# ScalarE's order around the similarity functions, and the cross-attention aggregate as one fp32 matmul instead of two rounded parts

### Which function is being tuned?

```python
x = x + attention(layernorm(x), w_qkv, w_o)            # 16 heads of 64
# cross attention: X = layernorm(x), C = ctx (2 x 512 x 128)
sim     = sigmoid(sim_beta + sim_alpha * einsum('bkd,btd->bkt', C, X))
max_idx = argmax(sim, axis=1)                          # the best context row of each token
mask    = one_hot(max_idx, K, axis=1)
agg     = einsum('bkt,btd->bkd', sim * mask, X) + C    # the aggregate
out_k   = agg / (sum(mask, axis=-1, keepdims=True) + 1.0)
x = x + (X + einsum('bkt,bkd->btd', sim, out_k))
x = x + experts(layernorm(x))                          # 8 experts, the best 2 of each token weighted
```

### What does the change do?

ScalarE copies a unit's turned probabilities between the two similarity exponentials in step 11, and ahead of the second tanh in step 12. GpSimd makes the second offset behind the second normalising of step 11. The aggregate takes mask and weighted tokens in fp32, with one matmul per piece instead of two, and VectorE no longer makes the two parts. The scale and offset of the similarity functions are computed on GpSimd in step 8 instead of on VectorE in step 7.

```diff
-        mask = sb("mask", [P, QT, K], F32R)
+        mask = sb("mask", [P, QT, K])
-        xm = sb("xm", [P, QT, D])
-        xmhi = sb("xmhi", [P, QT, D + 2], F32R)
-        xmlo = sb("xmlo", [P, QT, D], F32R)
+        xm = sb("xm", [P, QT, D + 2])
...
@@ GpSimd
+            def scale_and_offset():
+                pool.wait_ge(ld_ab, 32)
+                nc.gpsimd.tensor_scalar(nab[:, 0:2], ab[:, :], -1.0, None, ALU.mult)
+                nc.gpsimd.tensor_scalar(nab[:, 2:4], ab[:, :], 0.5, None, ALU.mult).then_inc(const_ready, 1)
...
             for i in range(STEPS):
+                if i == 8:
+                    scale_and_offset()
...
                 if i == 11:
                     offset_exponential(0)
-                    offset_exponential(1)
                 if i == 12:
                     sigmoid(0)
                 normalise(2 * i + 1)
+                if i == 11:
+                    offset_exponential(1)
...
@@ ScalarE
                 if i == 11:
                     sim_exponential(0)
-                    sim_exponential(1)
+                if i >= 1:
+                    copy_turned(2 * i - 2)
                 if i == 12:
                     simT_tanh(1)
-                if i >= 1:
-                    copy_turned(2 * i - 2)
                 if i == 16:
                     router_tanh(0)
                 if i < STEPS:
                     exponentials(2 * i + 1)
                 if i >= 1:
                     copy_turned(2 * i - 1)
+                if i == 11:
+                    sim_exponential(1)
...
@@ TensorE, aggregate
                         m = mask[:, g, c * P:(c + 1) * P]
-                        nc.tensor.matmul(bank_cross[c2][:, at:at + D + 2], m, xmhi[:, g], start=(g == 0), stop=False)
-                        last = nc.tensor.matmul(bank_cross[c2][:, at:at + D], m, xmlo[:, g], start=False, stop=(g == QT - 1))
+                        last = nc.tensor.matmul(bank_cross[c2][:, at:at + D + 2], m, xm[:, g], start=(g == 0),
+                                                stop=(g == QT - 1))
...
@@ VectorE, weight_token
-                s = done(nc.vector.tensor_scalar(xm[:, g], xn[:, t], smax[:, t:t + 1], -1.0, ALU.mult, ALU.mult))
-                after(s)
-                after(done(nc.vector.tensor_copy(xmhi[:, g, 0:D], xm[:, g])))
-                nc.vector.tensor_tensor(xmlo[:, g], xm[:, g], xmhi[:, g, 0:D].bitcast(F32), ALU.subtract).then_inc(xm_ready, 1)
+                nc.vector.tensor_scalar(xm[:, g, 0:D], xn[:, t], smax[:, t:t + 1], -1.0, ALU.mult, ALU.mult)\
+                    .then_inc(xm_ready, 1)
...
-            def scale_and_offset():
...
-            nc.vector.tensor_copy(xmhi[:, :, D:D + 2], ones[:, :].unsqueeze(1).to_broadcast([P, QT, 2])).then_inc(ones_ready, 1)
+            nc.vector.tensor_copy(xm[:, :, D:D + 2], ones[:, :].unsqueeze(1).to_broadcast([P, QT, 2])).then_inc(ones_ready, 1)
...
                 if i == 7:
                     copy_b1()
-                    scale_and_offset()
```

More of the change, by code:

```diff
@@ L980, in copy_wgtT @@
                 nc.vector.tensor_copy(wgtT[:, b * S:(b + 1) * S], bank_x[0:E, 0:S]).then_inc(wgtT_ready, 1)
-            def scale_and_offset():
-                dve.wait_ge(ld_ab, 32)
-                nc.vector.tensor_scalar(nab[:, 0:2], ab[:, :], -1.0, None, ALU.mult)
-                nc.vector.tensor_scalar(nab[:, 2:4], ab[:, :], 0.5, None, ALU.mult).then_inc(const_ready, 1)
             def copy_context(b):
```

### What does the profiler show before the change?

One profiled execution on the slowest core, in us unless ns is written; L12 is line 12 of the kernel. 1 busy time (PEld: TensorE's weight loads), 2 busy tenths in 40 slices (PEclk: granted clock), 3 DMA queues, 4 the chain that ended last, 5 costly groups with the idle time before them and its releaser, 6 DMA issues.

```text
span 158.4 us, 3251 instructions
## 1 busy us (share of the span) xinstructions
PE 152.7 (96%) x1127; PEld 125.0 (79%) x1127; DVE 90.3 (57%) x272; ACT 87.2 (55%) x246; POOL 62.0 (39%) x110
## 2 busy tenths in 40 slices
PE   6999999999999999988999999999999999999994
PEld 6856676666778777456687978979999999999993
DVE  1467667667774377779885554548944535141113
ACT  3016776655676268668735729469733543435530
POOL 1526977878875255356936400106510100000000
PEclk9999999999999999999999999999999999999999
DMA  4999422199000000000000000000000001000001
GB/s 121 236 269 352 89 70 66 20 287 299 1 0 0 4 0 0 0 0 4 2 0 4 0 2 0 4 0 0 0 4 0 0 4 33 0 0 6 0 0 33
DMA packets 15503, 7.57 MB, mean 48 GB/s; under 512 B 7256, under 2 KB 14464, under 8 KB 15488
## 3 DMA queue, kind: packets, MB, share of 16 engines
q1 hardware_dynamic: 15216, 7.24, 17.8%
q10 hardware_dynamic: 272, 0.13, 0.3%
HBM read 7.11 MB, written 0.26 MB: 47 GB/s over the span
## 4 chain that ended last, share of the span: by engine, by line
PE 92%; ACT 2%; DVE 2%; issue 1%; POOL 1%; ACTq 0%; POOLq 0%
PE bank L715 18%; PE bank L547 10%; PE bank L562 10%; PE bank L576 10%; PE bank L535 8%; PE bank L695 5%; PE bank L697 5%; PE bank L696 5%; PE bank L592 5%; PE bank L517 4%; PE bank L487 3%; PE bank L651 2%; PE bank L618 2%; PE bank L641 1%; PE bank L642 1%
## 5 line engine op out<-in xcount | busy, mean ns | idle before, releaser
L383 ACT ACTIVATE probs<-bank,nmax 128x256 f32<-128x256 f32 x64 | 29.8, 476 | 21.7 <-DVE nmax L865 21.7
L295 POOL TENSOR_SCALAR probs<-probs,rden 128x256 f32<-128x256 f32 x64 | 29.8, 478 | 27.4 <-DVE rden L870 27.3
L433 ACT ACTIVATE hid<-bank,b1s 128x256 f32<-128x256 f32 x64 | 25.1, 476 | 18.8 <-PE bank L697 18.7
L715 PE MATMUL bank<-w,hid 128*128 128x128 f32 x256 | 31.2, 276 | 0.0
L715 PEld LDWEIGHTS bank<-w,hid 128*128 128x128 f32 x256 | 29.9, 192 | 0.6 <-issue 0.5
L865 DVE TENSOR_REDUCE nmax<-bank 128x2 f32<-128x512 f32 x32 | 20.6, 684 | 9.2 <-PE bank L547 9.1
L391 ACT ACTIVATE probsT<-bank 128x512 f32<-128x512 f32 x32 | 19.1, 596 | 10.4 <-PE bank L562 10.4
L562 PEld LDWEIGHTS bank<-ident,probs 128*128 128x128 f32 x128 | 14.5, 141 | 9.2 <-issue 7.5
L562 PE MATMUL bank<-ident,probs 128*128 128x128 f32 x128 | 20.1, 279 | 1.6 <-ACT probsT L391 1.0
L1017 DVE SCALAR_TENSOR_TENSOR xr<-bank,wgt,xr 128x128 f32<-128x128 f32 x32 | 9.8, 346 | 17.7 <-PE bank L715 17.6
L695 PE MATMUL bank<-xThi,w1hi 128*128 128x256 f32 x64 | 19.7, 307 | 0.0
(11 more groups left out here) (99 smaller groups left out, 215.9 us busy)
## 6 DMA issues: line engine op xcount, KB each, us to landing
w1raw<-L_ffn_W SPq DMA_DIRECT2D x8, 256.0 KB, 3.6
w<-L_ffn_W SPq DMA_DIRECT2D x8, 256.0 KB, 4.8
wqkv<-L_attn_w_qkv SPq DMA_DIRECT2D x4, 256.0 KB, 4.5
wqkv<-L_attn_w_qkv SPq DMA_DIRECT2D x4, 128.0 KB, 3.5
ctx_sb<-ctx SPq DMA_DIRECT2D x1, 512.0 KB, 5.0
wo<-L_attn_w_o SPq DMA_DIRECT2D x1, 512.0 KB, 6.0
out<-xr SPq DMA_DIRECT2D x4, 64.0 KB, 1.5
xr<-x ACTq DMA_DIRECT2D x1, 128.0 KB, 2.9
```

The source lines that it names most:

```text
L295: last = nc.gpsimd.tensor_scalar(probs[:, u % NP, t], probs[:, u % NP, t], rden[:, u, t:t + 1], 1.0, ALU.mult, ALU.mult)
L383: last = nc.scalar.activation(probs[:, u % NP, t], bank_scores[u % NS][:, t * S:(t + 1) * S], ACT.Exp, bias=nmax[:, u, t:t + 1], accum_out ...
L433: last = nc.scalar.activation(hid[:, p % NHID, i], bank_hidden[p % 4][:, i * S:(i + 1) * S], ACT.Gelu, bias=b1s[:, c:c + 1])
L715: last = nc.tensor.matmul(expert_bank(n, g)[:, g * P:(g + 1) * P], hid[:, (2 * n + c // 2) % NHID, c % 2, g * P:(g + 1) * P], w2[:, e, c], ...
```

### How long did it take before?

| | before |
|---|---|
| median of 3 runs | 159.96 us (159.94 to 160.33) |
| profiled execution, its own time | 160.26 us |
| its span in the profile | 158.4 us |
| PE busy, whole span | 152.7 us (96%) |
| DVE / ACT / POOL busy | 90.3 / 87.2 / 62.0 us |
| chain of work that ended last | PE 92%, ACT 2%, DVE 2%, issue 1%, POOL 1% |
| PE busy from 66 to 71 us | 4.04 of 5.00 us |
| PE busy from 71 to 76 us | 4.54 of 5.00 us |
| PE busy from 76 to 81 us | 4.94 of 5.00 us |
| PE busy from 114 to 119 us | 5.00 of 5.00 us |
| granted TensorE clock | 1.00 |

### What was expected?

The matrix engine (TensorE), busy 152.7 of 158.4 us, was taken to set the end. 159.96 - 1.9 (aggregate) - 0.9 (copies) = 157.2 us, range 156.3 to 158.6, with chance 0.91 of faster.

### Did it help?

Run time went down by 0.83%.

The changed kernel took 158.69 us (median, 158.56 to 159.04) against 159.99 us before (159.94 to 160.33): a ratio of 0.9917, 95% interval 0.9899 to 0.9936. It is 1.3 us faster where 2.8 us had been forecast, and lies just above the forecast range of 156.3 to 158.6 us.

The account below looks back on a forecast made before the run.

Parts of the forecast that it names:

- The aggregate: Matmuls summing weighted tokens: one fp32 matmul per piece costs what one half of the pair cost, saving 16 x 0.12 = 1.9 us.
- That saved matmul work reaches the end: TensorE from about 76 us on hardly pauses, so work taken from it there should reach the end nearly whole.
- The copies: ScalarE, steps 11 and 12: earlier copies shorten TensorE's waits of 0.96 and 0.46 us; 0.9 us of 1.3 counted.
- VectorE's fewer instructions: VectorE loses two small instructions per token tile and two constants: about nothing on the path.
- The strongest way to be slower: fp32 matmul costs over twice half the pair; later second similarity exponential delays index search and row maxima: 160.6 us.
- the upper end: Top of the range, 158.6 us: the copies bring nothing and the second aggregate half its saving.

### Why the prediction missed

**What made the time.** TensorE works as long as before and waits less. The measure is the stretch from the start of the similarity matmuls to the start of the first aggregate: 15.58 us before, 14.38 us after. Of these 1.20 us, 0.84 us come from step 11. With its new order alone (the second similarity exponential moved behind the copies of the turned probabilities) the kernel took 159.22 us against 160.31 us, a ratio of 0.9936 where the whole change has 0.9917, and the stretch took 14.74 us. The copy no longer stands behind two exponentials of 0.81 us each but behind one, and TensorE's pause of 0.96 us before the next transposes is gone. The other 0.36 us appear only when VectorE no longer splits the weighted tokens into a rounded part and a remainder. The fp32 aggregate itself gave nothing.

**The aggregate: the failed step.** The prediction took one fp32 matmul for the price of one fp32r matmul, "so it should cost what one half of the pair cost", and counted 1.9 us. It had divided the 31.2 us of the expert layer by the 256 records of its row. But the program issues only 128 matmuls there: an fp32 matmul is two records. One costs 31.2/128 = 0.24 us, as much as the pair of fp32r matmuls that it replaces (2 x 0.12 us). The row was there to be read before: its count beside the loops of the program gives two records for each matmul, while the aggregate's fp32r lines have 16 records for 16 matmuls. With the fp32 aggregate alone, without the split, the kernel took 160.40 us against 160.31 us, and TensorE's 152.7 us and 1127 records are the same before and after the whole change. The Trainium skill says, in "FP8 and Floating Point Precision", section "TensorE Precision Notes", that true fp32 makes four passes through the array. The traces do not show passes; they fit more than one, with two records for a matmul, twice the time of fp32r at 130 columns and about four times at 256 (0.47 us against 0.12 us).

**That saved matmul work reaches the end: right.** With the aggregate as a single fp32r matmul per piece, which leaves the remainder out of the sums and has 16 records fewer, the ratio to the kernel before fell from 0.9917 to 0.9797, 1.9 us, and the profiled span from 157.2 to 155.5 us. The term was on the path, as said; it was only not saved.

**The copies: the sum about right, its parts not.** The prediction counted 0.9 us for the copies of both steps, out of 1.3 us that the two reorderings would gain at most. The two new orders without the other changes measured 160.31 - 159.15 = 1.16 us, and 0.85 us in the stretch. But the half of step 12, where a tanh changes places with a copy, is worth nothing by itself: alone it took 160.23 us against 160.24 us. TensorE's pause of 0.46 us did go, as forecast, and came back in two places. The step's second copy now has the tanh ahead of it, which makes a pause of 0.28 us; and VectorE's next row maximum comes no earlier, which makes one of 0.26 us. The prediction had seen that part is given back, and put it on both steps alike; by themselves step 12 gives back all, and step 11 keeps nearly its whole pause.

**VectorE's fewer instructions: "about nothing" was wrong by 0.36 us.** In the kernel before they are nearly free: with them gone, the aggregate in fp32 and the order as it was, the stretch went from 15.58 to 15.46 us. With the pauses of steps 11 and 12 gone they stand on the path, between the weighting of the tokens and the row maximum that the next exponential waits for. Put back into the changed kernel, they brought a pause of 0.27 us back and made the stretch 0.36 us longer. Whether they would pay as much with the order of step 11 alone was not tried, so the share of step 12 in these 0.36 us stays open. An estimate from TensorE's traces: three distances between starts of groups change here, from the projections to the transposes of step 12, from the scores to the product with the values behind them, and from the projections to the transposes of step 13. With step 11's order alone the first two took 1.49 and 1.06 us, with the fp32 aggregate alone, without the split, the third 0.97 us, together 3.52 us; in the changed kernel they took 0.94 + 1.42 + 0.94 = 3.30 us. So step 12 may be worth some 0.2 us there. The move of the two constants to GpSimd was not tried by itself either; with both new orders and the constants still on VectorE the stretch took 14.73 us, and with the whole change but the split put back 14.74 us.

**The strongest way to be slower.** It asked for two things. The first, an fp32 matmul that costs over twice one half of the pair, came true: 1.99/8 = 0.25 us against 0.12 us. The second, that the later second exponential holds up the row maxima, did not: with that exponential moved the kernel was 1.1 us faster. The price of the fp32 matmul belonged in the middle of the range and not in its tail.

**How near the range came is luck.** The measured 158.69 us lie 0.1 us above the upper end of 158.6 us. That end had the copies bring nothing and the aggregates 1.4 us; the runs show that the aggregates bring nothing and the waits 1.2 us.

### What carries over to other kernels?

Before the count of a group is used as a divisor, hold it against the loops of the program: two records for each matmul mean that a change of type that halves the program's matmuls may halve nothing. A change of order on an engine pays where it moves work behind the last copy that another engine waits for in that stretch; moved behind one copy and ahead of the next, it moves the wait. And when a pause is taken out of a chain, price what stands next in line again: VectorE's 0.5 us for the split of a token tile were worth 0.12 us of the stretch with the old order and 0.36 us with the new one.

### What did the runs show of the hardware?

At 130 columns, fp32r is worth only a factor of two over fp32: 8 matmuls took 1.04 us in fp32r and 1.99 us in fp32 in the first aggregate, 0.84 and 1.78 us in the second. At 256 columns it is worth about four. TensorE's timeline of the kernel after, in the expert layer, has fp32r matmuls of 256 columns 0.12 us apart:

```profile
113.10 0.28 PE L702 MATMUL bank<-xThi,w1hi 128*128 128x256 f32 x1
113.22 0.28 PE L703 MATMUL bank<-xTlo,w1hi 128*128 128x256 f32 x1
113.34 0.28 PE L704 MATMUL bank<-xThi,w1lo 128*128 128x256 f32 x1
```

The fp32 projections of the same size took 76.52 - 75.58 = 0.94 us (see the kernel after above) for four records, which are two matmuls: 0.47 us each. So an fp32r matmul of 130 columns costs nearly what one of 256 columns does (1.04/8 = 0.13 us and 0.84/8 = 0.11 us against 0.12 us). The trace does not show what holds the narrow one back; no run here tried other widths. Nor is every fp32 instruction of TensorE two records: the transposes of the probabilities are 128 in the program (32 units of 4) and 128 records in the trace.
